# A graph network and routed experts on one core: three items in the counting ring, single banks for both products, later additions, four slots of one-hots

## The chip, the cores and the metric

The kernel runs on one core of a Trainium2 chip. Its engines are called here TensorE (PE in the profile; its weight loads are PEld), VectorE (DVE), ScalarE (ACT), GpSimd (POOL) and SyncE (SP). The metric is the device time of one execution in microseconds. The median of three runs before the change is 1390.24 us.

## The reference, cut to what matters

```
x = x + gnn(layernorm(x), edges)                      # 6250 nodes, 256 wide, 106250 directed edges
    verts_w1 = v @ w1.T + b1                          # 128 wide
    sums = segment_sum(verts_w1[src], dst)            # dst, src = both directions of each edge
    out = v @ w0.T + b0 + pad(sums)
x = x + sum over experts of the chosen one (8, argmax of a softmax): p * (gelu(LN(x) W1 + b1) Wd[e] + bd[e])
```

The edge list is sorted by dst. The change lies in the stage that computes `sums` alone.

## The kernel before, in words

Three stages follow each other: `prepare` (until about 134 us: layernorm, both products), `graph` (until about 772 us), and the feed-forward part with routing and experts.

`graph` turns the sum over edges into matrix products. It counts edges: the nodes are padded to 49 tiles of 128, and three tiles make a **band** of dst nodes, 17 bands in all. For a band the matrix `counts` (source lane x 49 source tiles x 384 dst columns) is built and multiplied with `v1p`, the node vectors in two f16 parts.

How the counts come about:
- A dst **window** is 5 columns; its count matrix is one matmul (L806) of two one-hot matrices, `src_hot` and `col_hot`, that VectorE compares out of codes (L617, L619). VectorE makes them in **groups** (the program says batches) of 8 windows, in a ring of HOTS = 3 slots: `hot(b)` waits until TensorE has done the last item of group b-3.
- A **quad** is 4 windows, so a group is 2 quads and a band is 20 quads or 10 groups. A quad's result goes to PSUM in `win_ps`, whose ring has two entries of two banks. ScalarE reads each entry into `counts` (L725, and L729 for the band's last columns). TensorE may write item n only when item n-2 has been read (`free`).
- The edge list holds both directions but a band counts the source side of all 49 tiles; each pair of tiles outside the band's own is used in both directions. The part of the counts that earlier bands stored in `kept` (L756) comes back turned by a DMA (L574, `turned`, 6 slots), and VectorE adds it to `counts` in **blocks** of up to 4 source tiles (`add(c)`, L628). There are 108 blocks.
- For block c TensorE then waits for the addition (`turn_block`, L830: 12 transposes into a `win_ps` item), multiplies it into the band's own sum (`product`, L815, 8 matmuls, in `dst_ps`, two banks, one per band), and multiplies the turned copy of block c-2, which ScalarE has read (L739), into the sum of its source tiles (`to_sources`, L852, 6 matmuls, in `src_ps`, two banks). VectorE adds `src_ps` to `sumT` (`sum_sources`, L643, for block c-4, behind the addition of c) and `dst_ps` once a band (`sum_band`, L649).
- The band's own square goes through a **diagonal** item (L840, L748) and `add_diagonal` (L634); its product stands behind quad 8.
- New **code tiles** (9 small operations on VectorE, L225 to L233, then a code item L795, L711) are made in bands 1, 2, 3, 5, 7, 8, 10, 11, 13 and 15, on VectorE right behind the band's second group (i = 1), on TensorE behind quad 3.

Every engine runs its own list in order, written out by hand. While the quads of band b+1 are counted, the blocks of band b are worked off. TensorE's place for block c follows from `blocks_upto`. Behind these quads (0 to 19) of band b+1 TensorE turns a block of band b:

```
b: quads                      b: quads
1: 19                         8:  3 6 9 13 16 19
2: 9 19                       9:  2 5 8 11 14 17 19
3: 6 13 19                    10: 2 4 7 9 12 14 17 19
4: 6 13 19                    11: 2 4 6 8 11 13 15 17 19
5: 4 9 14 19                  12: 2 4 6 8 11 13 15 17 19
6: 3 7 11 15 19               13: 1 3 5 7 9 11 13 15 17 19
7: 3 6 9 13 16 19             14: 1 3 5 7 9 10 12 14 16 18 19
```

The 12 blocks of band 15 lie among the 7 quads of the last, one-tile band 16, and that band's own 12 blocks behind everything. Before the change VectorE adds the blocks of a band evenly over the 10 groups, rounded up:

```
upto = BLOCKS_TO[band] + -(-(to - BLOCKS_TO[band]) * (i + 1) // n)
```

Of the kernel before, what the change touches and what calls it, by code (L numbers as in the profile page):

```python
# [4 lines left out]
P = 128  # L5
# [28 lines left out]
HOTS = 3  # L34
# [33 lines left out]
LAG_ADD = 4  # L68
# [50 lines left out]

ITEMS = number_items()  # L120

# [393 lines left out]
def graph(nc, allocators, edge_rows, edges, kept, v1p, unscale, sumT, ident_f, ident_h,  # L515
# [6 lines left out]
    with ExitStack() as ctx:  # L522
# [26 lines left out]
        def halves(n):  # L549

            return win_ps[:, n % 2, :, :].rearrange("p w n -> p (w n)").bitcast(f16)
# [9 lines left out]
        with nc.Fori(0, n_pass) as taken:  # L561
            with nc.Block() as block:
# [27 lines left out]
                def _(dve):  # L590
# [45 lines left out]
                    def sum_sources(c):  # L636
# [6 lines left out]
                        nc.vector.scalar_tensor_tensor(v, src_ps[:, c % 2, 0:n * P], unscale[:, 0:1], v, ALU.mult, ALU.add).then_inc(src_added, 1)  # L643

                    def sum_band(band):
                        wide = tiles_in(band) * P
                        dve.wait_ge(dst_ok, band + 1)
                        v = sumT[:, band * BN:band * BN + wide]
                        nc.vector.scalar_tensor_tensor(v, dst_ps[:, band % 2, 0:wide], unscale[:, 0:1], v, ALU.mult, ALU.add).then_inc(dst_added, 1)  # L649
# [6 lines left out]
                    for i in range(batches_in(0)):  # L656
                        hot(0, i)
                        if i == 1:
                            for q in codes_in(0):
                                code(q)  # L660
# [46 lines left out]
                def _(act):  # L707
                    def read_codes(q):
# [3 lines left out]
                                       win_ps[:, n % 2, :, :].rearrange("p w n -> p (w n)")[:, 0:2 * P].rearrange(  # L712
                                           "p (a w) -> p a w", w=P)).then_inc(item_read, 1)

                    def read_quad(band, i):
# [8 lines left out]
                        if full:  # L724
                            last = nc.scalar.copy(counts[:, band % 2, :, at:at + full * WIN].rearrange("p h (w r) -> p h w r", r=WIN),  # L725
                                                  win_ps[:, n % 2, 0:full, 0:WCOL].rearrange("p w (h r) -> p h w r", r=WIN))
                        if full < whole:
                            at, rest = at + full * WIN, tiles_in(band) * P - at - full * WIN
                            last = nc.scalar.copy(counts[:, band % 2, :, at:at + rest],  # L729
                                                  win_ps[:, n % 2, full, 0:WCOL].rearrange("p (h r) -> p h r", r=WIN)[:, :, 0:rest])  # L730
# [52 lines left out]
                def _(pe):  # L783
                    def free(n):

                        if n >= 2:
                            pe.wait_ge(item_read, n - 1)

                    def turn_codes(q):
# [3 lines left out]
                        to = win_ps[:, n % 2, :, :].rearrange("p w n -> p (w n)")  # L793
# [4 lines left out]
                    def quad(band, i):  # L798
# [5 lines left out]
                        for w in range(min(QUAD_W, windows_in(band) - i * QUAD_W)):  # L804
                            pair, half = (i % BATCH_Q * QUAD_W + w) // PAIR, w % PAIR
                            last = nc.tensor.matmul(win_ps[:, n % 2, w, 0:WCOL], src_hot[:, b % HOTS, pair, :, half],  # L806
# [3 lines left out]
                    def to_band(band, first_tile, n, start, stop):  # L810

                        wide = tiles_in(band) * P
                        for t in range(first_tile, first_tile + n):
                            for part in range(PARTS):
                                last = nc.tensor.matmul(dst_ps[:, band % 2, 0:wide], v1p[:, part, t, :], counts[:, band % 2, t, 0:wide],  # L815
# [28 lines left out]
                    def to_sources(c):  # L844
# [3 lines left out]
                        if c >= 2:  # L848
                            pe.wait_ge(src_added, c - 1)
                        for k in range(nt):  # L850
                            for part in range(PARTS):
                                last = nc.tensor.matmul(src_ps[:, c % 2, 0:n * P], v1p[:, part, band * CT + k, :],  # L852
# [10 lines left out]
                    for band in range(BANDS):  # L863
# [655 lines left out]
```

## Time and profile before

| | |
|---|---|
| median of 3 runs | 1390.24 us (1389.19 to 1390.74) |
| the profiled execution | 1388.18 us, of which the span of instructions is 1386.4 us |
| mean granted clock | 0.952 of full speed |
| TensorE busy | 1158.4 us, 84% |
| VectorE busy | 811.5 us, 59% |
| ScalarE busy | 636.4 us, 46% |
| GpSimd busy | 191.0 us, 14% |

Busy shares are means over three stages with different limits. A timeline row merges instructions of one kind that follow each other: its second number is the time from the first start to the last end, and in brackets stands how long the engine sat idle before it and who released it. Consecutive TensorE operations overlap, so that a row can begin before the one above has ended; the time that a piece takes from TensorE is the distance between starts.

### The profile page before, as it was taken

What the parts mean: (1) busy time and instruction counts of PE and PEld (TensorE: products, weight loads), DVE (VectorE), ACT (ScalarE), POOL (GpSimd) and SP (SyncE); (2) the same over time, 40 slices, a digit from 0 to 9 for tenths busy, and PEclk for the clock granted to TensorE, in tenths of its full rate; (3) what the DMA queues carried; (4) which work ended last, traced back from release to release, by engine and by line L of the source; (5) the groups of instructions that cost most, each with busy time, mean ns of one, the idle gap of its engine ahead of it and who ended that gap; (6) DMA issues with size and microseconds to landing.
All of it is one profiled execution on the core that took longest, in us unless ns stands there. A gap on an engine that the chain in (4) does not pass through costs nothing. (4 is left out here: it accounts for less than half of the span.)

```text
span 1386.4 us, 19322 instructions
## 1 busy us (share of the span) xinstructions
PE 1158.4 (84%) x7143; PEld 773.9 (56%) x7143; DVE 811.5 (59%) x1473; ACT 636.4 (46%) x754; POOL 191.0 (14%) x185
## 2 busy tenths in 40 slices
PE   3895667778888888888899399999999279999996
PEld 1562334445555555555566245555555268888885
DVE  6884988878877766776766434334332843333332
ACT  0231888777776666766655044444543001111110
POOL 2356010000000000000000000000000044444421
PEclk8897899999999999999999699999999689999998
DMA  6123477645664443543342436555332156555520
GB/s 227 47 91 104 153 240 212 159 129 138 149 132 109 109 109 69 109 97 85 83 87 46 156 122 212 185 210 197 118 132 116 46 219 217 182 183 166 183 88 13
DMA packets 255114, 188.09 MB, mean 136 GB/s; under 512 B 154147, under 2 KB 238372, under 8 KB 254896
## 3 DMA queue, kind: packets, MB, share of 16 engines
q1 hardware_dynamic: 191600, 100.36, 26.6%
q0 software_dynamic: 11984, 46.72, 9.8%
q10 hardware_dynamic: 51440, 39.79, 8.7%
q8 instruction: 60, 0.98, 0.3%
q14 instruction: 30, 0.25, 0.1%
HBM read 65.61 MB, written 85.20 MB: 109 GB/s over the span
## 5 line engine op out<-in xcount | busy, mean ns | idle before, releaser
L725 ACT CAST counts<-win_ps 128x980 f16<-128x980 f32 (+1 forms) x311 | 285.8, 978 | 151.0 <-PE win_ps L806 150.8
L806 PE MATMUL win_ps<-col_hot,src_hot 128*128 128x245 f16 x1258 | 185.5, 280 | 58.2 <-ACT counts L725 45.1
L1479 PE MATMUL down<-wd,HT 128*128 x896 | 203.2, 380 | 0.0
L1318 PE MATMUL r_up<-r_xT,w 128*128 128x512 f32 x416 | 196.9, 598 | 0.3 <-ACT r_work L1269 0.3
L619 DVE TENSOR_TENSOR col_hot<-cols,codes 128x1960 f16<-128x1960 f16 x164 | 192.0, 1171 | 0.0
L806 PEld LDWEIGHTS win_ps<-col_hot,src_hot 128*128 128x128 f16 x1258 | 115.7, 100 | 128.7 <-issue 32.7
L1479 PEld LDWEIGHTS down<-wd,HT 128*128 128x128 f32 x896 | 166.6, 191 | 20.5
L815 PE MATMUL dst_ps<-counts,v1p 128*128 128x384 f16 (+1 forms) x914 | 159.8, 316 | 0.6 <-DVE counts L634 0.6
L739 ACT COPY turned_back<-win_ps 128x1536 f16<-128x1536 f16 (+3 forms) x108 | 137.6, 1274 | 33.5 <-PE win_ps L830 26.5
L1456 ACT COPY HT<-e_tps 128x512 f32<-128x512 f32 x56 | 32.8, 587 | 254.5 <-PE e_tps L1467 254.5
L852 PE MATMUL src_ps<-turned_back,v1p 128*128 128x512 f16 (+3 forms) x600 | 140.6, 369 | 0.5 <-DVE sumT L643 0.5
L1269 ACT ACTIVATE r_work<-r_up,b1c 128x512 f32<-128x512 f32 x104 | 71.4, 687 | 140.6 <-PE r_up L1318 140.6
L643 DVE SCALAR_TENSOR_TENSOR sumT<-src_ps,unscale,sumT 128x512 f32<-128x512 f32 (+2 forms) x108 | 77.5, 718 | 87.8 <-PE src_ps L852 87.4
L1138 DVE COPY r_work<-back 128x512 f32<-128x512 f32 x52 | 35.9, 691 | 149.2 <-PE back L1329 149.2
L617 DVE TENSOR_TENSOR src_hot<-lanes,codes 128x1024 f16<-128x1024 f16 x164 | 111.9, 682 | 12.6 <-PE win_ps L806 11.0
L628 DVE TENSOR_TENSOR counts<-counts,turned 128x1536 f16<-128x1536 f16 (+3 forms) x108 | 91.4, 847 | 46.1 <-ACT counts L729 46.1
L1441 DVE TENSOR_TENSOR e_Y<-down,bdr 128x256 f32<-128x256 f32 x56 | 23.8, 424 | 156.4 <-PE down L1479 156.4
L830 PE MATMUL win_ps<-ident_h,counts 128*128 128x128 f16 x1128 | 80.5, 219 | 40.3 <-ACT counts L725 38.0
L815 PEld LDWEIGHTS dst_ps<-counts,v1p 128*128 128x128 f16 x914 | 82.1, 98 | 40.2 <-DVE counts L634 0.9
L1408 POOL DMA_INDIRECT R<-rows,who_read x56 | 54.3, 970 | 360.7 <-SPq L1390 343.9
L1318 PEld LDWEIGHTS r_up<-r_xT,w 128*128 128x128 f32 x416 | 72.2, 192 | 56.5 <-issue 53.7
L830 PEld LDWEIGHTS win_ps<-ident_h,counts 128*128 128x128 f16 x1128 | 67.0, 97 | 62.2 <-issue 54.3
(192 smaller groups left out, 1185.9 us busy)
## 6 DMA issues: line engine op xcount, KB each, us to landing
rows<-r_work SPq DMA_DIRECT2D x26, 1024.0 KB, 4.0
wd<-in_Wd SPq DMA_DIRECT2D x8, 1024.0 KB, 7.3
X<-in_x SPq DMA_DIRECT2D x13, 512.0 KB, 8.0
residual<-X SPq DMA_DIRECT2D x13, 512.0 KB, 2.8
r_work<-residual SPq DMA_DIRECT2D x13, 512.0 KB, 5.1
rows<-r_work SPq DMA_DIRECT2D x13, 512.0 KB, 3.4
kept<-counts ACTq DMA_DIRECT2D x1, 4416.0 KB, 13.7
kept<-counts ACTq DMA_DIRECT2D x1, 4128.0 KB, 13.7
```

Of the source, the lines that this page charges most:

```text
L617: nc.vector.tensor_tensor(src_hot[:, s, :, :, :], lanes1[:, :, :].unsqueeze(1).to_broadcast([P, BATCH // PAIR, P, PAIR]), each(0, P), ALU. ...
L619: nc.vector.tensor_tensor(col_hot[:, s, :, :, :], cols[:, :, :].unsqueeze(1).to_broadcast([P, BATCH // PAIR, WCOL, PAIR]), each(1, WCOL), ...
L628: nc.vector.tensor_tensor(v, v, turned[:, c % FETCHED, 0:n, 0:wide], ALU.add).then_inc(added, 1)
L643: nc.vector.scalar_tensor_tensor(v, src_ps[:, c % 2, 0:n * P], unscale[:, 0:1], v, ALU.mult, ALU.add).then_inc(src_added, 1)
L725: last = nc.scalar.copy(counts[:, band % 2, :, at:at + full * WIN].rearrange("p h (w r) -> p h w r", r=WIN), win_ps[:, n % 2, 0:full, 0:WC ...
L739: nc.scalar.copy(back[:, c % RING, 0:nt, 0:n, :], halves(at)[:, 0:CT * BLOCK * P].rearrange("p (k t l) -> p k t l", k=CT, t=BLOCK)[:, 0:nt ...
L806: last = nc.tensor.matmul(win_ps[:, n % 2, w, 0:WCOL], src_hot[:, b % HOTS, pair, :, half], col_hot[:, b % HOTS, pair, :, half], start=Tru ...
L815: last = nc.tensor.matmul(dst_ps[:, band % 2, 0:wide], v1p[:, part, t, :], counts[:, band % 2, t, 0:wide], start=(start and t == first_til ...
L830: last = nc.tensor.transpose(to[:, k, u, :], counts[:, band % 2, t + u, k * P:(k + 1) * P], ident_h[:, :])
L852: last = nc.tensor.matmul(src_ps[:, c % 2, 0:n * P], v1p[:, part, band * CT + k, :], back[:, c % RING, k, 0:n, :], start=(k == 0 and part ...
L1318: last = nc.tensor.matmul(up[:, j % 2, :], w1[:, k, j * P:(j + 1) * P], xT[:, k, :], start=(k == 0), stop=(k == K1 - 1))
L1479: last = nc.tensor.matmul(down[:, n % 3, 0:D], HT[:, n % 3, j, :], wd[:, j, ds(e * D, D)], start=(j == 0), stop=(j == KH - 1))
```

## The change

Four sizes change: the ring `win_ps` has 3 items (`ITEM_RING`), `dst_ps` and `src_ps` have one bank each, one-hots have 4 slots, and `sum_sources` stands 3 blocks behind the addition. A new table `ADDED_BY` puts the addition of a block that TensorE turns during group d behind the one-hots of group d+3 (`LEAD`). The product of block c in the band's sum now stands behind the turning of block c+1, and `to_sources(c)` waits until the sum of block c-1 is read.

```diff
-HOTS = 3
+HOTS = 4
+LEAD = 3
+ITEM_RING = 3
-LAG_ADD = 4
+LAG_ADD = 3
+def added_by():
+    due = [BATCHES_TO[band + 1] + i // BATCH_Q for band in range(BANDS - 1) for i in range(quads_in(band + 1))
+           for _ in range(blocks_upto(band, i) - (blocks_upto(band, i - 1) if i else BLOCKS_TO[band]))]
+    return [sum(x + LEAD <= b for x in due) for b in range(BATCHES_TO[BANDS])]
+ADDED_BY = added_by()
-        win_ps = pb("win_ps", [P, 2, QUAD_W, 256], f32)
-        dst_ps = pb("dst_ps", [P, 2, 512], f32)
-        src_ps = pb("src_ps", [P, 2, 512], f32)
+        win_ps = pb("win_ps", [P, ITEM_RING, QUAD_W, 256], f32)
+        dst_ps = pb("dst_ps", [P, 512], f32)
+        src_ps = pb("src_ps", [P, 512], f32)
...
@@ VectorE @@
-                    for band in range(BANDS):
-                        c, to = BLOCKS_TO[band], BLOCKS_TO[band + 1]
-                        n = batches_in(band + 1) if band + 1 < BANDS else 0
+                    c = 0
+                    for band in range(-1, BANDS - 1):
+                        n = batches_in(band + 1)
                         for i in range(n):
                             hot(band + 1, i)
                             if i == 1:
                                 for q in codes_in(band + 1):
                                     code(q)
-                            if i == 2 and band:
+                            if band >= 1 and i == min(LEAD, n - 1):
                                 sum_band(band - 1)
-                            if i == 3:
-                                add_diagonal(band)
-                            upto = BLOCKS_TO[band] + -(-(to - BLOCKS_TO[band]) * (i + 1) // n)
-                            while c < upto:
+                            while c < ADDED_BY[BATCHES_TO[band + 1] + i]:
                                 add(c)
                                 behind(c)
                                 c += 1
-                        if n == 0:
-                            sum_band(band - 1)
+                            if band >= 0 and i == min(DIAG_USED // BATCH_Q, n - 1):
+                                add_diagonal(band)
+                    for band in range(BANDS - 2, BANDS):
+                        if band == BANDS - 1:
                             add_diagonal(band)
-                        while c < to:
+                        while c < BLOCKS_TO[band + 1]:
+                            if c == BLOCKS_TO[BANDS - 1] + 1:
+                                sum_band(BANDS - 2)
                             add(c)
                             behind(c)
                             c += 1
@@ TensorE @@
-                        if n >= 2:
-                            pe.wait_ge(item_read, n - 1)
+                        if n >= ITEM_RING:
+                            pe.wait_ge(item_read, n - ITEM_RING + 1)
...
-                        if c >= 2:
-                            pe.wait_ge(src_added, c - 1)
+                        if c:
+                            pe.wait_ge(src_added, c)
...
-                            if parts_left == to - BLOCKS_TO[band] + 1 and band >= 2:
-                                pe.wait_ge(dst_added, band - 1)
+                            if parts_left == to - BLOCKS_TO[band] + 1 and band >= 1:
+                                pe.wait_ge(dst_added, band)
...
                             turn_block(c)
-                            product(BLOCKS[c][1], BLOCKS[c][2])
+                            if c > BLOCKS_TO[band]:
+                                product(BLOCKS[c - 1][1], BLOCKS[c - 1][2])
                             if c >= LAG_BACK:
                                 to_sources(c - LAG_BACK)
```

VectorE's list at the end of band 12's one-hots and the start of band 13's (blocks of bands 11 and 12). The names: `src_hot` and `col_hot` are one group of one-hots, `counts<-counts,turned` is the addition of a block, `sumT<-src_ps` the sum of a source block. Before the change, from the ninth group of band 12 to the second of band 13:

```order
L617 TENSOR_TENSOR src_hot<-lanes,codes 128x1024
L619 TENSOR_TENSOR col_hot<-cols,codes 128x1960
L628 TENSOR_TENSOR counts<-counts,turned 128x384
L643 SCALAR_TENSOR_TENSOR sumT<-src_ps,unscale,sumT 128x512
L617 TENSOR_TENSOR src_hot<-lanes,codes 128x1024
L619 TENSOR_TENSOR col_hot<-cols,codes 128x1960
L617 TENSOR_TENSOR src_hot<-lanes,codes 128x1024
L619 TENSOR_TENSOR col_hot<-cols,codes 128x1960
L628 TENSOR_TENSOR counts<-counts,turned 128x1536
L643 SCALAR_TENSOR_TENSOR sumT<-src_ps,unscale,sumT 128x512
L617 TENSOR_TENSOR src_hot<-lanes,codes 128x1024
L619 TENSOR_TENSOR col_hot<-cols,codes 128x1960
```

And with the change, from the third group of band 13 to its fifth (`sumT<-dst_ps` is `sum_band`; band 13's code tile stands ahead of the first row, behind the second group):

```order
L628 TENSOR_TENSOR src_hot<-lanes,codes 128x1024
L630 TENSOR_TENSOR col_hot<-cols,codes 128x1960
L639 TENSOR_TENSOR counts<-counts,turned 128x384
L654 SCALAR_TENSOR_TENSOR sumT<-src_ps,unscale,sumT 128x512
L628 TENSOR_TENSOR src_hot<-lanes,codes 128x1024
L630 TENSOR_TENSOR col_hot<-cols,codes 128x1960
L660 SCALAR_TENSOR_TENSOR sumT<-dst_ps,unscale,sumT 128x384
L628 TENSOR_TENSOR src_hot<-lanes,codes 128x1024
L630 TENSOR_TENSOR col_hot<-cols,codes 128x1960
L639 TENSOR_TENSOR counts<-counts,turned 128x1536
L654 SCALAR_TENSOR_TENSOR sumT<-src_ps,unscale,sumT 128x512
```

The addition of band 11's last block (128x384) stood behind the ninth group of band 12 and stands now behind the third of band 13. That of band 12's first block stood behind the first group of band 13 and stands now behind the fifth.

TensorE's list over the first quads of band 13. 8 matmuls of L806 are two quads and 4 are one; L840 turns the diagonal, L830 a block, L795 the codes. Before:

```order
L806 MATMUL win_ps<-col_hot,src_hot 128x245 x8
L840 MATMUL win_ps<-ident_h,counts 128x128 x9
L806 MATMUL win_ps<-col_hot,src_hot 128x245 x4
L830 MATMUL win_ps<-ident_h,counts 128x128 x12
L815 MATMUL dst_ps<-counts,v1p 128x384 x8
L852 MATMUL src_ps<-turned_back,v1p 128x512 x6
L806 MATMUL win_ps<-col_hot,src_hot 128x245 x4
L795 MATMUL win_ps<-ident_f,merge 128x128 x2
L806 MATMUL win_ps<-col_hot,src_hot 128x245 x4
L830 MATMUL win_ps<-ident_h,counts 128x128 x12
L815 MATMUL dst_ps<-counts,v1p 128x384 x8
```

And with the change (L813 is the counting, L847 and L837 the turnings, L802 the codes, L859 the product into the sources, L822 that into the band):

```order
L813 MATMUL win_ps<-col_hot,src_hot 128x245 x8
L847 MATMUL win_ps<-ident_h,counts 128x128 x9
L813 MATMUL win_ps<-col_hot,src_hot 128x245 x4
L837 MATMUL win_ps<-ident_h,counts 128x128 x12
L859 MATMUL src_ps<-turned_back,v1p 128x512 x6
L813 MATMUL win_ps<-col_hot,src_hot 128x245 x4
L802 MATMUL win_ps<-ident_f,merge 128x128 x2
L813 MATMUL win_ps<-col_hot,src_hot 128x245 x4
L837 MATMUL win_ps<-ident_h,counts 128x128 x12
L822 MATMUL dst_ps<-counts,v1p 128x384 x8
```

Quads, turnings and source products keep their places. The product into `dst_ps` has left its place behind the band's first turning and follows one block later.

## Rows read from the trace of the kernel before

**Rows 1.** Windows; columns: window, its us, busy us per engine, clock, DMA.
```profile
176.00:199.00 23.00, 14.38 (x95) 8.33 (x96) 21.42 (x32) 19.04 (x23) 2.10 (x2) 0.93 0.81 242
206.00:216.00 10.00, 7.26 (x48) 4.71 (x49) 10.00 (x14) 6.16 (x8) 0.95 (x1) 0.83 0.85 273
312.00:348.00 36.00, 28.44 (x219) 17.74 (x220) 28.12 (x41) 26.14 (x29) 2.10 (x2) 1.00 0.50 133
```

**Rows 2.** Waits of the graph stage, 133 to 770 us: total us, times, longest.
```profile
ACT counts L725 <- PE win_ps L806: 150.8, 113, 3.2
...
DVE counts L628 <- ACT counts L729: 46.1, 15, 5.4
...
PE win_ps L830 <- ACT counts L725: 38.0, 68, 1.0
```

**Rows 3.** Timeline, a round of two quads, band 13: start, us, engine, operation.
```profile
641.13 1.05 PE L806 MATMUL win_ps<-col_hot,src_hot 128*128 128x245 f16 x8
...
641.77 1.85 ACT L725 CAST counts<-win_ps 128x980 f16<-128x980 f32 x2 [1.59 <-PE win_ps L806]
...
642.90 0.83 PE L830 MATMUL win_ps<-ident_h,counts 128*128 128x128 f16 x12 [0.71 <-ACT counts L725]
...
643.56 1.46 PE L815 MATMUL dst_ps<-counts,v1p 128*128 128x384 f16 x8
...
644.86 1.46 PE L852 MATMUL src_ps<-turned_back,v1p 128*128 128x512 f16 x6
...
646.16 1.06 PE L806 MATMUL win_ps<-col_hot,src_hot 128*128 128x245 f16 x8
```

**Rows 4.** Timeline, a round of five quads, ending with row 312.38.
```profile
304.71 0.83 PE L830 MATMUL win_ps<-ident_h,counts 128*128 128x128 f16 x12 [0.27 <-ACT counts L725]
...
307.98 1.05 PE L806 MATMUL win_ps<-col_hot,src_hot 128*128 128x245 f16 x8
...
308.62 0.69 DVE L617 TENSOR_TENSOR src_hot<-lanes,codes 128x1024 f16<-128x1024 f16 x1 [3.32 <-PE win_ps L806]
...
312.38 0.66 PE L830 MATMUL win_ps<-ident_h,counts 128*128 128x128 f16 x9 [0.69 <-ACT counts L725]
```

**Rows 5.** Timeline, one-hots, an addition and the turning that waited for it.
```profile
324.65 0.68 DVE L617 TENSOR_TENSOR src_hot<-lanes,codes 128x1024 f16<-128x1024 f16 x1
...
326.34 0.95 DVE L628 TENSOR_TENSOR counts<-counts,turned 128x1536 f16<-128x1536 f16 x1
...
327.42 0.83 PE L830 MATMUL win_ps<-ident_h,counts 128*128 128x128 f16 x12 [0.36 <-DVE counts L628]
```

**Rows 6.** Timeline of VectorE, first row of a code tile and next addition.
```profile
658.28 0.28 DVE L225 TENSOR_SCALAR merge<-rows,first 128x128 int32<-128x128 int32 x1
...
661.11 0.95 DVE L628 TENSOR_TENSOR counts<-counts,turned 128x1536 f16<-128x1536 f16 x1
```

**Rows 7.** Lines: the reading of a diagonal item.
```profile
L748 ACT COPY diag<-win_ps 128x1152 f16<-128x1152 f16 x16 | 17.9, 1119 | 0.0
```

**Rows 8.** Timeline, a code item and the next item on TensorE.
```profile
354.89 0.41 PE L795 MATMUL win_ps<-ident_f,merge 128*128 128x128 f32 x2 [0.34 <-ACT counts L725]
...
355.77 0.83 PE L830 MATMUL win_ps<-ident_h,counts 128*128 128x128 f16 x12 [0.47 <-ACT counts L725]
```

**Rows 9.** Timeline, the first two turnings on TensorE.
```profile
198.97 0.66 PE L830 MATMUL win_ps<-ident_h,counts 128*128 128x128 f16 x9 [0.69 <-ACT counts L725]
...
214.38 0.83 PE L830 MATMUL win_ps<-ident_h,counts 128*128 128x128 f16 x12
```

**Rows 10.** Timeline of the last band.
```profile
756.83 0.59 PE L852 MATMUL src_ps<-turned_back,v1p 128*128 128x512 f16 x2
...
757.46 0.75 DVE L643 SCALAR_TENSOR_TENSOR sumT<-src_ps,unscale,sumT 128x512 f32<-128x512 f32 x1
...
766.27 2.52 DVE L643 SCALAR_TENSOR_TENSOR sumT<-src_ps,unscale,sumT 128x512 f32<-128x512 f32 x3 [0.35 <-PE src_ps L852]
...
767.17 0.59 PE L852 MATMUL src_ps<-turned_back,v1p 128*128 128x512 f16 x2 [0.50 <-DVE sumT L643]
```

More of the change, by code:

```diff
@@ L549, in halves @@
         def halves(n):
-            return win_ps[:, n % 2, :, :].rearrange("p w n -> p (w n)").bitcast(f16)
+            return win_ps[:, n % ITEM_RING, :, :].rearrange("p w n -> p (w n)").bitcast(f16)
         n_pass = nc.alloc_registers("n_pass", engines=mybir.ALL_ENGINES)
@@ L648, in sum_band @@
                         v = sumT[:, band * BN:band * BN + wide]
-                        nc.vector.scalar_tensor_tensor(v, dst_ps[:, band % 2, 0:wide], unscale[:, 0:1], v, ALU.mult, ALU.add).then_inc(dst_added, 1)
+                        nc.vector.scalar_tensor_tensor(v, dst_ps[:, 0:wide], unscale[:, 0:1], v, ALU.mult, ALU.add).then_inc(dst_added, 1)
                     def behind(c):
@@ L725, in read_quad @@
                             last = nc.scalar.copy(counts[:, band % 2, :, at:at + full * WIN].rearrange("p h (w r) -> p h w r", r=WIN),
-                                                  win_ps[:, n % 2, 0:full, 0:WCOL].rearrange("p w (h r) -> p h w r", r=WIN))
+                                                  win_ps[:, n % ITEM_RING, 0:full, 0:WCOL].rearrange("p w (h r) -> p h w r", r=WIN))
                         if full < whole:
@@ L729, in read_quad @@
                             last = nc.scalar.copy(counts[:, band % 2, :, at:at + rest],
-                                                  win_ps[:, n % 2, full, 0:WCOL].rearrange("p (h r) -> p h r", r=WIN)[:, :, 0:rest])
+                                                  win_ps[:, n % ITEM_RING, full, 0:WCOL].rearrange("p (h r) -> p h r", r=WIN)[:, :, 0:rest])
                         last.then_inc(item_read, 1)
@@ L792, in turn_codes @@
                         free(n)
-                        to = win_ps[:, n % 2, :, :].rearrange("p w n -> p (w n)")
+                        to = win_ps[:, n % ITEM_RING, :, :].rearrange("p w n -> p (w n)")
                         for k in range(2):
@@ L805, in quad @@
                             pair, half = (i % BATCH_Q * QUAD_W + w) // PAIR, w % PAIR
-                            last = nc.tensor.matmul(win_ps[:, n % 2, w, 0:WCOL], src_hot[:, b % HOTS, pair, :, half],
+                            last = nc.tensor.matmul(win_ps[:, n % ITEM_RING, w, 0:WCOL], src_hot[:, b % HOTS, pair, :, half],
                                                     col_hot[:, b % HOTS, pair, :, half], start=True, stop=True)
@@ L814, in to_band @@
                             for part in range(PARTS):
-                                last = nc.tensor.matmul(dst_ps[:, band % 2, 0:wide], v1p[:, part, t, :], counts[:, band % 2, t, 0:wide],
+                                last = nc.tensor.matmul(dst_ps[:, 0:wide], v1p[:, part, t, :], counts[:, band % 2, t, 0:wide],
                                                         start=(start and t == first_tile and part == 0),
@@ L847, in to_sources @@
                         pe.wait_ge(item_read, ITEMS["block", c] + 1)
-                        if c >= 2:
-                            pe.wait_ge(src_added, c - 1)
+                        if c:
+                            pe.wait_ge(src_added, c)
                         for k in range(nt):
                             for part in range(PARTS):
-                                last = nc.tensor.matmul(src_ps[:, c % 2, 0:n * P], v1p[:, part, band * CT + k, :],
+                                last = nc.tensor.matmul(src_ps[:, 0:n * P], v1p[:, part, band * CT + k, :],
                                                         back[:, c % RING, k, 0:n, :],
@@ L898, in _ @@
                             turn_diagonal(band)
-                            diagonal()
                         while c < to:
@@ L902, in _ @@
                             c += 1
+                        if to > BLOCKS_TO[band]:
+                            product(BLOCKS[to - 1][1], BLOCKS[to - 1][2])
+                        if n == 0:
+                            diagonal()
                     for c in range(len(BLOCKS) - LAG_BACK, len(BLOCKS)):
```

9 lines of the change are left out of this document (2 added, 7 removed).

## The prediction

> **What bounds the kernel now.** The change touches the graph stage alone, about 134 to 772 us of the 1386.4 us span. I read its windows first: in 312 to 348 us TensorE is busy 79%, VectorE 78% and ScalarE 73% [rows 1]. No engine is full. Next the waits: TensorE waits 38.0 us ahead of turned blocks for ScalarE's reading, ScalarE 150.8 us for TensorE's quads, VectorE 46.1 us for a band's last columns ahead of an addition [rows 2]. TensorE and ScalarE take turns. The timelines show how, and I count in **rounds**: from the start of one block's turning to the next, with k quads between.
>
> The fixed part of a round is 3.26 us of TensorE: 0.66 turning, 1.30 product into the band, 1.30 into the sources (distances of starts) [rows 3]. Then the quads. ScalarE starts to read the first 0.64 us after TensorE starts it, and TensorE may use the entry again 1.13 us after that: 1.77 us for k = 2, the round is 5.03 [rows 3]. Each further quad costs one reading, 0.88 us: k = 5 gives 3.26 + 1.77 + 3 x 0.88 = 7.67, and the trace has 7.67 from turning to turning [rows 4]. A quad itself takes TensorE 0.44 us (eight matmuls, 1.05 us with the tail of the last, are 0.11 each) [rows 3], so a round of one quad costs 3.26 + 0.44, with no wait. Rounds explain this stage, and the change must be judged on them.
>
> **Three items in the ring.** With a third entry the item after quad m needs the reading of quad m-2 alone. For k = 2 the turning can follow at 0.88 and not 1.77, for k above 2 at 0.88(k-1): each round would be about 0.88 us shorter. This is the gain on offer.
>
> **Later additions.** A turning waits for the addition of its block. The addition of a block that is turned in group d now stands behind the one-hots of group d+3. These need the slot of group d-1 (four slots), so they cannot start before TensorE has finished the last quad of group d-1. Before, the addition stood behind the one-hots of group d or an earlier one, whose slot of three was free since group d-3 at the latest. So a new chain opens: from the start of the last quad of d-1, 0.64 us to VectorE's start (308.62 for a quad started at 307.98) [rows 4], 1.69 us one-hots, 1.08 us from the addition's start to the turning's [rows 5]. That is 3.41 us, while TensorE has one or two further quads to do, 0.44 to 1.77 us.
>
> Let m be the number of quads of the round up to the end of group d-1. With m = 0 group d-1 was finished before the round's fixed work, which covers the chain, and the gain is had. Otherwise the wait after the 3.26 us is 3.41 for m = 1, 3.85 for m = 2 (one quad more), and 1.69 more for every two further: 5.10, 5.54, 6.79, 7.23, 8.92 for m = 3, 4, 5, 6, 8. Against the quads' cost before (k = 2, 3, 4, 5, 6, 7, 10: 1.77, 2.65, 3.53, 4.40, 5.28, 6.16, 8.80). The places of the blocks give 83 rounds for bands 2 to 14:
>
> ```
> k, m    rounds   each   sum
> 2, 0    26      -0.89  -23.1
> 1, 0     2       0       0
> 2, 1    12      +1.64  +19.7
> 3, 1    11      +0.76   +8.4
> 3, 2    11      +1.20  +13.2
> 4, 2     9      +0.32   +2.9
> 5 to 10 12      +0.26 to +1.14 but twice +0.12   +7.8
> ```
>
> Sum **+28.9 us**. The rounds of band 13 gain, those of 7 to 12 lose.
>
> Corrections, each against what the rounds held before:
> - Diagonal items: ScalarE reads one in 1.12 us [rows 7], about 1.05 in a row with others. In bands 2 to 12 it now lies in the wait: 11 x -1.05 = **-11.6**. Bands 13 and 14: 0.
> - Code items: 0.88 us each on TensorE before [rows 8], hidden in four bands now, nearly kept in three: **-3.8**.
> - The diagonal's product (0.98 us by 6 of the 8 matmuls of 1.30) filled a wait before. Where rounds have m = 0 or end behind it, it costs: about **+2.0**.
> - Code tiles on VectorE take 2.83 us [rows 6], behind the second group of a band. The additions of the previous band's last blocks now stand behind them: four times in full (blocks of bands 3, 5, 8, 9), 0.6 in band 6, and 1.65 each in 11 and 13, where a round of 4.15 us leaves 1.2 of the 2.83 free: **+15.1**. Before, these additions stood ahead of the codes. The bound below is 0, if slack I do not see covers them, the bound above 7 x 2.83 = 19.8.
> - In the first rounds of bands 3, 4 and 5 `sum_band` and `add_diagonal` lie in the chain: 3 x 1.5 = **+4.5**.
> - What VectorE's blocking cost before goes. The first two turnings lie 15.41 us apart [rows 9]; turning and product 1.48, ten quads 8.80, diagonal 1.05 and codes 0.88 are 12.2, and VectorE was busy 10.00 of 10 us there [rows 1]. With three groups of that band and its codes already made I get 11.95 (five groups 8.45, `sum_band` 0.53, diagonal 0.68, addition 1.08, 1.2 of waits for items). 3.5 less, of which 0.9 is in the list already, and 1.4 of the 1.58 us that VectorE idled in 176 to 199 us [rows 1]: **-4.0**. I take a like stall in band 4, whose one-hot groups have a code tile too, at two thirds of 2.6: **-1.7**.
>
> Together +29.4. The band-16 quads save one wait of a diagonal, **-0.8**.
>
> **Single banks.** For the band's sum: the sum stands behind the band's fourth group, the first product of the next band at its second turning; several microseconds lie between, cost 0. For the sources: the product of c waits until the sum of c-1 is read. Between two of them lie turning and product, 1.96 us, and the sum needs about 0.2 to start, 0.75 to run and 0.15 back: hidden in full blocks. In the last band the blocks are one tile deep. There a source product starts every 1.10 us; now it is serial, 0.63 us to the sum's start (756.83 to 757.46) and 0.90 from there to the next product (766.27 to 767.17) [rows 10], 1.53. Eleven steps give 11 x 0.43 = 4.7, with the start of the run at most 0.6 more: **+5.3**. The Trainium skill (Perfetto Trace Analysis, Matmuls) says that independent groups should rotate through banks so that one's evacuation overlaps the next one's matmuls. By that rule the time would be that of the rival on the source bank. The trace before has two banks in use and cannot show it; in the rows less than 1.1 us of other work lies between products in the last band alone.
>
> Sum: 29.4 - 0.8 + 5.3 = **+34 us**. The profiled execution took 1388.2 us; against it 1422; it lies 2 us below the median, so I say **1424 us**. Each term is good to about a third; the largest doubt is in the code tiles and in how long rounds line up.
>
> **The rivals.**
> - *The additions come in time and the ring pays* (faster). The point that decides is the start of the one-hots ahead of an addition: if it lies 2.77 us (1.69 + 1.08) or more ahead of TensorE's arrival, nothing is late. Then 38 rounds of two quads and 43 longer ones gain 0.88 each, 71 us, diagonals and codes 15 more; product, tail and bands in which VectorE is full (its 17 us of one-hots a band beside 2.83 of codes) give back about 20: 1325 us. For it: the waits on ScalarE are real. Against it: the slot arithmetic has no slack, and VectorE waited for exactly this event at 308.62 [rows 4]. Chance 0.07.
> - *Nothing in the end*: the gains of rounds 2, 0 and of the diagonals equal the losses, if the codes and the long rounds cost nothing: 1390 to 1400. Chance 0.05.
> - *The one source bank binds everywhere* (slower): if VectorE, held up ahead of one-hots, came to a sum only after the next turning and product, each of the 84 blocks of bands 1 to 14 would pay the 1.1 us of start, sum and return: 92 us more, 1516. Against it: the sum follows its addition at once in VectorE's list, and TensorE has 1.96 us of work behind that addition. Chance 0.02.
> - *The clock falls as well* (slower still). In 206 to 216 us TensorE had waits of about 1 us between its pairs of quads and was granted 0.83 of 2.4 GHz [rows 1]: a third of these 10 us ran at 1.2 GHz, 1.7 us lost. With waits of 2 to 3 us in every round of bands 2 to 12 this may come once a band: 10 x 1.7 more, 1441. Against it: in 312 to 348 us TensorE idled 21% and the clock stayed 1.00 [rows 1]. The Trainium skill (TensorE: Matmul & The Clock Gate, A second HAM failure mode: psum-queue depth-cycling) tells of short idles between groups of matmuls that make the clock swing; the rows have it only in the bands with one or two blocks. Chance 0.10.
>
> **How the numbers follow.** My forecast has 0.76 (1408 to 1436 is its own range), the rivals 0.07, 0.05, 0.02 and 0.10. The range reaches down to 1404, since half of the code and long-round terms may be hidden, and up to 1441. A measurement tells about 0.2%, 2.8 us, from no change. Faster is the first rival and a little of the second, 0.08; same 0.02; slower 0.90.
>
> **What would show it.** In the profile after, TensorE's waits ahead of turned blocks should be put down to VectorE's additions, some 50 times and mostly 1 us or more each, and those on ScalarE should have nearly gone. VectorE should wait for quads ahead of one-hots in most groups. Rounds 2, 0 should take 4.15 us, rounds 2, 1 6.67, rounds 3, 2 7.11, and source products in the last band should start 1.53 us apart. Wrong is the prediction if the waits on additions are few: then the time is near 1325.

## The result and the profile after

| | before | after |
|---|---|---|
| median | 1390.49 us | 1455.51 us (1454.74 to 1456.56) |
| profiled span | 1386.4 us | 1453.0 us |
| mean granted clock | 0.952 | 0.933 |

The ratio is 1.0466 [1.045, 1.0483]: 65 us slower, where the prediction said 34 (1404 to 1441). Nearly all of it lies in the graph stage: its last product ends at 834.6 us in place of 769.0, 65.6 us later. The windows after the change (window, its length, busy us of TensorE, its loads, VectorE, ScalarE, GpSimd, granted clock, DMA), over the stage and around 340 us:

```profile
157.00:837.00 680.00, 523.29 (x3984) 335.59 (x3984) 465.67 (x641) 422.63 (x443) 12.38 (x10) 0.95 0.45 112
330.00:350.00 20.00, 13.46 (x90) 8.04 (x87) 14.43 (x25) 10.75 (x14) 2.60 (x2) 0.83 0.69 194
```

The stage before the change, in the same columns:

```profile
157.00:770.00 613.00, 504.70 (x3986) 319.71 (x3984) 459.44 (x636) 427.17 (x442) 10.79 (x10) 0.99 0.51 124
```

TensorE's clock over the stage is 0.95 in place of 0.99. Summed over the trace's clock record TensorE ran at 1.2 GHz for 71.7 us of the stage (from 157 us to its last product), before for 10.2. The waits of the stage (who waited, for whom: us in total, times, longest), to set beside [rows 2]:

```profile
ACT counts L732 <- PE win_ps L813: 151.2, 95, 5.4
...
DVE src_hot L628 <- PE win_ps L813: 128.1, 60, 5.4
PE win_ps L837 <- DVE counts L639: 119.1, 60, 7.8
...
DVE sumT L654 <- PE src_ps L859: 44.7, 46, 3.4
...
PE win_ps L837 <- ACT counts L732: 1.4, 3, 0.5
```

The 38.0 us ahead of turned blocks for ScalarE are 1.4 now, and 119.1 us of waiting for VectorE's additions stand in their place, 60 times, 2 us each. VectorE in turn waits 128.1 us for TensorE's quads ahead of `src_hot`: the slot of group d-1. For the single source bank TensorE waits 1.7 us in all, 3 times. A round of three quads, m = 1, shows the whole chain:

```profile
550.12 0.84 PE L837 MATMUL win_ps<-ident_h,counts 128*128 128x128 f16 x12 [2.30 <-DVE counts L639]
...
553.40 1.50 PE L813 MATMUL win_ps<-col_hot,src_hot 128*128 128x245 f16 x12
...
554.04 0.69 DVE L628 TENSOR_TENSOR src_hot<-lanes,codes 128x1024 f16<-128x1024 f16 x1 [3.32 <-PE win_ps L813]
...
555.74 0.95 DVE L639 TENSOR_TENSOR counts<-counts,turned 128x1536 f16<-128x1536 f16 x1
...
556.75 0.84 PE L837 MATMUL win_ps<-ident_h,counts 128*128 128x128 f16 x12 [1.85 <-DVE counts L639]
```

From the quads' start at 553.40 it is 0.64 us to VectorE's one-hots, 1.70 to the addition, 1.01 to the turning, with TensorE idle for 1.85; the round takes 6.63 us. A regular round of two quads with m = 0 has no wait:

```profile
692.48 0.83 PE L837 MATMUL win_ps<-ident_h,counts 128*128 128x128 f16 x12
...
696.63 0.83 PE L837 MATMUL win_ps<-ident_h,counts 128*128 128x128 f16 x12
```

It takes 4.15 us (before 5.03, [rows 3]). And the last band has its source products 1.53 us apart, in series with the sums (before 1.10, [rows 10]):

```profile
817.70 0.59 PE L859 MATMUL src_ps<-turned_back,v1p 128*128 128x512 f16 x2 [0.27 <-ACT turned_back L746]
...
818.33 0.75 DVE L654 SCALAR_TENSOR_TENSOR sumT<-src_ps,unscale,sumT 128x512 f32<-128x512 f32 x1 [0.44 <-PE src_ps L859]
...
819.23 0.59 PE L859 MATMUL src_ps<-turned_back,v1p 128*128 128x512 f16 x2 [0.27 <-ACT turned_back L746]
```

From the sum's start to the next product it is 0.90 us, as forecast. The brackets put TensorE's last wait down to ScalarE's copy of the turned block; that the single bank sets the distance is shown by the run with two banks below.

What the prediction's sum left out, and had only as a rival, is in this piece, the last block of band 5:

```profile
328.53 0.69 DVE L628 TENSOR_TENSOR src_hot<-lanes,codes 128x1024 f16<-128x1024 f16 x1 [4.98 <-PE win_ps L813]
...
330.23 0.28 DVE L236 TENSOR_SCALAR merge<-rows,first 128x128 int32<-128x128 int32 x1
...
333.06 0.69 DVE L628 TENSOR_TENSOR src_hot<-lanes,codes 128x1024 f16<-128x1024 f16 x1
...
334.75 0.75 DVE L639 TENSOR_TENSOR counts<-counts,turned 128x1152 f16<-128x1152 f16 x1
...
335.56 1.14 PE L837 MATMUL win_ps<-ident_h,counts 128*128 128x128 f16 x9 [4.84 <-DVE counts L639]
...
336.50 2.77 PE L822 MATMUL dst_ps<-counts,v1p 128*128 128x384 f16 x8
...
339.06 1.98 PE L859 MATMUL src_ps<-turned_back,v1p 128*128 128x512 f16 x6
```

VectorE starts one-hots at 328.53, then come nine operations of a code tile, one-hots again at 333.06 and the addition at 334.75. TensorE waits 4.84 us, and then its eight product matmuls take 2.77 us and the six for the sources start 2.56 after them, where 1.30 was the distance before [rows 3]. The clock record has 1.2 GHz from 333.3 to 340.1 us: the clock fell within the wait and came back 4.5 us after it. The stage has 16 such falls, and each begins within or right behind an idle time of TensorE of 1.87 us or longer; most idle times of about 2 us have no fall behind them. The time that each band's counting took, from one band's last columns to the next (bands 1 to 15):

```
before 19.2 22.8 26.2 26.7 28.7 31.9 35.6 37.5 35.9 43.0 44.6 46.6 46.2 51.2 53.8
after  18.5 19.7 30.4 31.4 36.8 38.5 41.5 42.1 44.6 52.5 48.9 51.4 49.2 45.0 57.5
```

Bands 1 and 2 gain, where VectorE had been the limit; in the interval to band 14, where blocks of band 13 are worked off and every round has m = 0, 6 us are gained. All others lose.

The starts of the turnings divide the 65.6 us of the stage:

| | measured | forecast |
|---|---|---|
| ahead of the first turning | +2.6 | 0 |
| from there to the last turning of band 14 (the 83 rounds of the prediction) | +55.5 | +29.4 |
| from there to the last product | +7.5 | +4.5 |

In 62 of the 83 rounds the clock stayed up throughout. Together they lie 0.9 us below the times that the prediction's arithmetic of k and m gives for them (3.26 plus the quads' term, without its corrections). The other 21 have a stretch at 1.2 GHz, 66.8 us in all, and lie 35.6 us above it.

### The profile page after: what moved, and what is told of

It reads as the page before. It is cut to its first block and busy times, and to the rows that moved or that the text cites. A ratio compares the mean times of both kernels' runs of the same rounds, so it can differ in the third digit from the quotient of the medians.

```text
span 1453.0 us, 19326 instructions
## 1 busy us (share of the span) xinstructions
PE 1176.2 (81%) x7143; PEld 790.1 (54%) x7143; DVE 815.4 (56%) x1473; ACT 631.1 (43%) x754; POOL 192.4 (13%) x185
## 5 line engine op out<-in xcount | busy, mean ns | idle before, releaser
L813 PE MATMUL win_ps<-col_hot,src_hot 128*128 128x245 f16 x1258 | 179.3, 279 | 31.7 <-ACT counts L732 18.8
L628 DVE TENSOR_TENSOR src_hot<-lanes,codes 128x1024 f16<-128x1024 f16 x164 | 113.0, 689 | 130.8 <-PE win_ps L813 128.1
L837 PE MATMUL win_ps<-ident_h,counts 128*128 128x128 f16 x1128 | 86.9, 229 | 122.1 <-DVE counts L639 119.1
L1490 PEld LDWEIGHTS down<-wd,HT 128*128 128x128 f32 x896 | 167.4, 192 | 20.8
L822 PE MATMUL dst_ps<-counts,v1p 128*128 128x384 f16 (+1 forms) x914 | 173.5, 335 | 0.1
L813 PEld LDWEIGHTS win_ps<-col_hot,src_hot 128*128 128x128 f16 x1258 | 118.1, 100 | 92.2 <-DVE col_hot L630 20.6
L859 PE MATMUL src_ps<-turned_back,v1p 128*128 128x512 f16 (+3 forms) x600 | 146.1, 380 | 4.3 <-ACT turned_back L746 2.7
L837 PEld LDWEIGHTS win_ps<-ident_h,counts 128*128 128x128 f16 x1128 | 71.3, 102 | 143.7 <-DVE counts L639 137.3
L1467 ACT COPY HT<-e_tps 128x512 f32<-128x512 f32 x56 | 32.8, 585 | 256.1 <-PE e_tps L1478 256.1
L822 PEld LDWEIGHTS dst_ps<-counts,v1p 128*128 128x128 f16 x914 | 87.6, 104 | 50.7 <-issue 12.7
L859 PEld LDWEIGHTS src_ps<-turned_back,v1p 128*128 128x128 f16 x600 | 58.5, 101 | 63.3 <-issue 10.9
```

Of the source, the lines that this page charges most:

```text
L628: nc.vector.tensor_tensor(src_hot[:, s, :, :, :], lanes1[:, :, :].unsqueeze(1).to_broadcast([P, BATCH // PAIR, P, PAIR]), each(0, P), ALU. ...
L813: last = nc.tensor.matmul(win_ps[:, n % ITEM_RING, w, 0:WCOL], src_hot[:, b % HOTS, pair, :, half], col_hot[:, b % HOTS, pair, :, half], s ...
L822: last = nc.tensor.matmul(dst_ps[:, 0:wide], v1p[:, part, t, :], counts[:, band % 2, t, 0:wide], start=(start and t == first_tile and part ...
L837: last = nc.tensor.transpose(to[:, k, u, :], counts[:, band % 2, t + u, k * P:(k + 1) * P], ident_h[:, :])
L859: last = nc.tensor.matmul(src_ps[:, 0:n * P], v1p[:, part, band * CT + k, :], back[:, c % RING, k, 0:n, :], start=(k == 0 and part == 0), ...
L1490: last = nc.tensor.matmul(down[:, n % 3, 0:D], HT[:, n % 3, j, :], wd[:, j, ds(e * D, D)], start=(j == 0), stop=(j == KH - 1))
```

## The experiments

Twelve kernels, each against the kernel before on the same chip; times are medians, and ratios are to the kernel before, with a 95% interval. Not all ran on the same chip, and a kernel before had 1389.0 to 1392.8 us beside them, so that differences of 2 or 3 us between experiments mean little. Unless said otherwise an edit is made to the changed kernel, 1455.5 us.

**LEAD = 2.**

```diff
-LEAD = 3
+LEAD = 2
```

> LEAD = 2: the addition of a block turned in group d stands behind the one-hots of group d+2, whose slot was free since group d-2. Theory A (the additions come too late, and the idle engine then loses its clock): the chain has 3.7 us or more of other work over it nearly everywhere, TensorE's waits on additions fall from 119 us to under 15 us, the half-rate stretches of the graph stage fall back to a few, and the third ring item pays: 1325 to 1345 us. Theory B (the single banks or the ring cost the time): stays at 1440 to 1460 us.

Measured 1347.96 us, ratio 0.9687 [0.9671, 0.9704]; 20.5 us of the stage at 1.2 GHz. One digit moves 107 us and turns the loss into a gain of 3.1%. The single banks and the ring of three are the same in both, so theory B is out. Theory A is right in kind and 3 us too low. The wait for the slot has nearly gone, from 128.1 us, and TensorE still waits 27.0 us for additions, where under 15 were expected:

```profile
DVE src_hot L628 <- PE win_ps L813: 3.3, 5, 1.6
```

**A fifth slot.**

```diff
-HOTS = 4
+HOTS = 5
-FETCHED = 6
+FETCHED = 5
```

> Additions stay where the change put them, but one-hots have a fifth slot (turned blocks get 5 slots in place of 6 to make room), so that group d+3 needs the slot of group d-2. Theory A: what counts is the slot and not the place in the list, so this is worth as much as LEAD = 2: 1325 to 1350 us. Rival: the place in the list itself is too late (VectorE has too much ahead of an addition): 1420 us or more.

Measured 1354.48 us, 0.9735 [0.9718, 0.9752]. With the additions exactly where the change put them, the slot (and the smaller ring of turned blocks that makes room for it) is worth 101 us; the time lies 4 us above the expectation's range. Here too the wait for the slot has gone:

```profile
DVE src_hot L628 <- PE win_ps L813: 6.5, 4, 2.0
```

The rival is out. TensorE waits 32.8 us for additions, and 30.7 us of the stage are at 1.2 GHz.

**Filled waits.** In `turn_block`, for the 55 blocks with m above 0, with `DUMMIES = 24` (the function that lists them in `LATE` is left out):

```diff
-                        pe.wait_ge(added, c + 1)
                         free(at)
+                        if c in LATE:
+                            for x in range(DUMMIES):
+                                nc.tensor.transpose(to[:, x % 3, x % BLOCK, :], ident_h[:, :], ident_h[:, :])
+                        pe.wait_ge(added, c + 1)
```

> The change with 24 more transposes (1.33 us at full clock) into the free ring item ahead of the wait for the addition, in the 55 blocks with m above 0 only; they are overwritten. Theory A (about 30 us of the 65 us are TensorE at half clock): the waits are filled, the clock stays up, and the time falls to 1425 to 1438 us although TensorE does more. Rival (the part that I missed is waiting, not clock): 1455 to 1470 us.

Measured 1434.72 us, 1.0316 [1.0296, 1.0336]. 1320 more matmuls make the kernel 21 us faster, within theory A's range. The stage's window:

```profile
157.00:818.00 661.00, 574.79 (x5298) 398.04 (x5295) 465.22 (x643) 422.88 (x442) 12.37 (x10) 0.99 0.47 116
```

The clock is 0.99, 17.1 us at 1.2 GHz in place of 71.7. The waits are not gone, they are filled (a turning, the filling of the next round behind its quads, L852, and the turning that it stands ahead of):

```profile
312.74 0.84 PE L856 MATMUL win_ps<-ident_h,counts 128*128 128x128 f16 x12 [0.55 <-DVE counts L655]
...
319.45 1.51 PE L852 MATMUL win_ps<-ident_h 128*128 128x128 f16 x24 [0.60 <-ACT counts L748]
...
323.69 0.68 PE L856 MATMUL win_ps<-ident_h,counts 128*128 128x128 f16 x9 [2.72 <-DVE counts L655]
```

The filling ends at 320.96 and the turning starts at 323.69: this wait, with a code tile ahead of the addition, is longer than the filling by 2.7 us, and such places are where some of the 17.1 us can come from. The second filling gives each block as many transposes as its wait should hold (its list made from k and m, `FILLERS.get(c, 0)` in place of 24):

> As the run with 24 extra transposes, but with as many in each block as its wait by the round arithmetic holds (less 0.4 us), so that no round gets longer and the early bands are filled too. If the clock is the whole of what the prediction missed (31 us), half-rate time in the graph stage falls below 14 us and the time to 1424 to 1430 us. If the clock is worth only the 21 us that the first filling gave: 1432 to 1437 us, with half-rate time below 17 us all the same.

Measured 1442.23 us, 1.0374 [1.0355, 1.0392], with 34.1 us at 1.2 GHz; neither expectation held.

```profile
157.00:826.00 669.00, 587.11 (x5376) 405.97 (x5376) 465.96 (x643) 423.21 (x443) 12.38 (x10) 0.97 0.46 114
```

This filling puts 14 in place of 24 transposes into the rounds of four quads, and the clock fell more often. That those three kernels differ in time as they differ in clock speaks for the clock: 71.7, 34.1 and 17.1 us at half rate, 1455.5, 1442.2 and 1434.7 us, 0.35 and 0.38 us lost against them for each more at 1.2 GHz. What the filling itself costs is in these two figures, so they are rather low than high. Pairs of equal rounds give a price without it. The first two rows are the turnings that open and end band 8's last round (three quads, m = 1) in the changed kernel, and the next two are the same turnings in the run with the codes behind the additions (below), where the clock stayed up:

```profile
453.02 1.46 PE L837 MATMUL win_ps<-ident_h,counts 128*128 128x128 f16 x12 [5.12 <-DVE counts L639]
...
461.15 0.84 PE L837 MATMUL win_ps<-ident_h,counts 128*128 128x128 f16 x12 [2.19 <-DVE counts L639]
```

```profile
448.92 0.84 PE L837 MATMUL win_ps<-ident_h,counts 128*128 128x128 f16 x12 [2.30 <-DVE counts L639]
...
455.56 0.84 PE L837 MATMUL win_ps<-ident_h,counts 128*128 128x128 f16 x12 [2.19 <-DVE counts L639]
```

That round takes 8.13 us (453.02 to 461.15) with 3.1 us at 1.2 GHz, and 6.63 us without: 0.48 us for each. It can be less: the round from 305.5 us has 3.4 us at 1.2 GHz and lies only 0.33 us above the arithmetic.

**The PSUM part undone**: `ITEM_RING = 2`, `dst_ps` and `src_ps` with two banks and their waits as before; additions, four slots, LAG_ADD and the product's place one block later stay.

> The change with its PSUM part undone: ring of 2 items and double banks for both products; late additions, four one-hot slots, LAG_ADD 3 stay. Theory A: rounds with m = 0 go back from 4.15 to 5.03 us (26 rounds, +23 us), diagonals and codes cost a little again, the last band gets its 5 us back: 1465 to 1480 us. Theory B (single banks cost): below 1450 us.

Measured 1480.95 us (1473.83 to 1485.44), 1.0652 [1.062, 1.0684]. That is 1 us above theory A's range, with runs 11.6 us apart. The late additions (with all else that stays) cost 90 us, and ring and banks together give 25 of them back. TensorE waits only 79.2 us for additions here, 54 times, since it arrives later, held up by ScalarE's reading (47.6 us ahead of quads). The profiled run, the fastest of the four, has 78.5 us of the stage at 1.2 GHz, so the clock is part of these 90 us too.

**Codes behind the additions.** In VectorE's list of a band's second group the code tile is moved behind the loop of additions.

> The change with one move: in the second group of a band VectorE makes the code tile behind the additions and not ahead of them. The prediction gave this place +15.1 us without the clock. If that term is right: 1455.5 - 11 to 15 for the waits and up to 4 more for the clock, 1436 to 1444 us, and TensorE's longest waits on additions (4.7 to 5.1 us around 335, 453 and 505 us) are 2.8 us shorter. Rival (what follows the codes then waits instead): above 1450 us.

Measured 1449.63 us, 1.0419 [1.0391, 1.0447]: 6 us, half of what was expected and in neither range. Blocks turned in the previous band's last group (quads 18 and 19) are added behind the third group, and that still comes behind the codes; only those of the group ahead of it are freed. The trace shows both. The four rounds that are freed took 9.90, 9.46, 5.73 and 5.73 us (from 443.1, 495.7, 602.4 and 696.6 us), 8.8 us more than 7.08, 6.63, 4.16 and 4.16 here. The rounds behind the last two took 3.83 us each and take 4.90 and 5.31 here, 2.6 us lost again. The wait of 4.84 us at 335 us stayed as long.

> LEAD = 2 with the code tiles behind the additions. With LEAD = 2 TensorE still waits 27 us on additions, with waits up to 6.1 us. If these are the code tiles: 1334 to 1342 us against 1348. Rival (they are the long rounds of the early bands, VectorE being full there): 1345 to 1350 us.

Measured 1340.70 us, 0.9634 [0.961, 0.9657], as expected, 7 us less than LEAD = 2; the longest wait for an addition fell from 6.1 to 3.3 us.

**Two source banks in the last band**, with LEAD = 2: the second bank of ring entry 0 serves odd blocks of band 16, and `to_sources(c)` waits for the sum of c-2 there.

> LEAD = 2, and in the last band the odd blocks' source products go to a bank of the counting ring that is free by then, so that there are two banks again for the 12 small blocks. The single bank's price was put at 5.3 us: source products start 1.1 us apart in place of 1.53, and the time is 1343 to 1344 us. Rival (the series is hidden by something that ends later): 1348 us.

Measured 1343.28 us, 0.9659 [0.9637, 0.9681]: 4.7 us less than LEAD = 2 by the medians, 3.9 by the ratios, whose intervals overlap. The trace settles it: from the last turning of band 15 to the last product it is 23.0 us in place of 26.9, 3.9 us less. The source products start 1.10 and 1.35 us apart in turn, and not 1.10 throughout as expected.

**LEAD = 1.**

> LEAD = 1: the addition stands behind the one-hots of group d+1. If only the slot arithmetic matters, the rest of the waits on additions goes: 1335 to 1345 us. If VectorE is then held up ahead of the one-hots by the sums of source blocks (they wait for TensorE's product two blocks on), as before the change, TensorE waits for one-hots and for additions of a band that is not counted: 1350 to 1370 us.

Measured 1330.32 us, 0.9564 [0.9538, 0.9589], below the expectation's lower line. The waits with LEAD = 2 and then with LEAD = 1:

```profile
DVE sumT L654 <- PE src_ps L859: 68.1, 63, 3.4
...
DVE sumT L660 <- PE dst_ps L822: 33.0, 14, 4.0
...
PE win_ps L837 <- DVE counts L639: 27.0, 21, 6.1
```

```profile
DVE sumT L654 <- PE src_ps L859: 72.9, 67, 3.4
...
DVE sumT L660 <- PE dst_ps L822: 18.4, 10, 3.1
PE win_ps L837 <- DVE counts L639: 15.4, 16, 2.6
```

VectorE is held up by TensorE's source products about as long in both (68.1 and 72.9 us). The wait that the kernel before had on VectorE for a band's last columns ahead of an addition, 46.1 us [rows 2], is in neither: one group of delay is enough to take it away. What LEAD = 1 has over LEAD = 2 is the shorter waits in the other two rows, and 6.8 us at 1.2 GHz in place of 20.5.

> LEAD = 1 with three slots of one-hots. If what decides is slots less lead (the slot that the one-hots ahead of an addition need), this is like LEAD = 2 with four slots, 1348 us, and like LEAD = 3 with five, 1354 us: 1343 to 1355 us. Rival (only the place of the addition in the list counts): 1330 us.

Measured 1331.68 us, 0.9583 [0.9567, 0.9598], within the interval of four slots, as the rival had it. The expectation fell: slots less lead is 2 here, as in LEAD = 2 and in the five slots (1348 and 1354 us). With the slot two groups off, the place in the list decides too: each further group ahead of an addition is 1.7 us of VectorE's time, and a code tile may come ahead of it. By how much each of the two counts was not separated.

**The pieces together.** LEAD = 1, codes behind the additions, two source banks in the last band.

> LEAD = 1, code tiles behind the additions, and two banks for the source products of the last band. Alone LEAD = 1 gave 1330.3 us; the tail gave 4.7 us and the codes 7.3 us beside LEAD = 2. With LEAD = 1 the additions hardly wait for codes any more, so the codes give 0 to 3 us and the tail 4.7 us: 1322 to 1326 us. Rival (the pieces overlap): 1330 us.

Measured 1352.95 us, 0.9734 [0.9718, 0.9751]: 23 us worse than LEAD = 1 alone. VectorE around the second group of band 7:

```profile
335.50 1.17 DVE L636 TENSOR_TENSOR col_hot<-cols,codes 128x1960 f16<-128x1960 f16 x1
...
340.45 0.62 DVE L666 SCALAR_TENSOR_TENSOR sumT<-dst_ps,unscale,sumT 128x384 f32<-128x384 f32 x1 [3.78 <-PE dst_ps L828]
...
340.99 0.28 DVE L236 TENSOR_SCALAR merge<-rows,first 128x128 int32<-128x128 int32 x1
...
343.82 0.69 DVE L634 TENSOR_TENSOR src_hot<-lanes,codes 128x1024 f16<-128x1024 f16 x1
...
343.96 0.44 PE L808 MATMUL win_ps<-ident_f,merge 128*128 128x128 f32 x2 [0.54 <-DVE merge L244]
```

`sum_band` follows LEAD, so it now stood in the second group, at 340.45, where it waits for the band's last product, and the codes behind it. They end at 343.8; TensorE's code item waits for them, if only 0.54 us, and the next one-hots begin only then. What grows is TensorE's waiting for additions, from the 15.4 us of LEAD = 1:

```profile
PE win_ps L843 <- DVE counts L645: 28.3, 18, 3.9
```

And the clock falls again: 44.4 us of the stage at 1.2 GHz, with LEAD = 1 alone 6.8. At 0.38 us for each that would be 14 of the 23 us, an estimate. The last kernel keeps the second bank, takes the codes back and puts `sum_band` behind the fourth group (the bank's lines are left out):

```diff
-LEAD = 3
+LEAD = 1
-                            if band >= 1 and i == min(LEAD, n - 1):
+                            if band >= 1 and i == (3 if n > 4 else 1):
...
```

> LEAD = 1 with the codes left ahead of the additions, two source banks for the last band, and sum_band behind the fourth group again and not behind the second. In the run called best the codes came behind sum_band, which waits for the band's last product, and the time rose to 1353 us. If that order is the whole cause, this kernel has LEAD = 1's 1330.3 us less the tail's 4.7 us, 1325 to 1327 us, and up to 3 us less where VectorE waited 18.4 us for the band's sum: 1322 to 1327 us. If the tail's bank does the harm together with LEAD = 1: above 1340 us.

Measured **1324.47 us** (1323.69 to 1326.94), 0.9531 [0.9506, 0.9556], faster than both kernels, 64.5 us under the kernel before on the same chip, and within the expectation. The second bank does no harm, then. Codes and `sum_band` moved at once, so which of the two moves did the harm in the run before was not separated. TensorE is busy 492 of these 551 us, at full clock but for 3.4 us:

```profile
157.00:708.00 551.00, 492.25 (x3988) 322.69 (x3985) 461.23 (x643) 418.11 (x444) 13.25 (x10) 1.00 0.57 138
```

## Why the prediction was wrong, and what of it held

1. *Rounds explain the stage*: held. The arithmetic of k and m gave 4.15, 6.67 and 7.11 us; the trace has 4.15, 6.63 and 7.08 in regular rounds, and over the 62 rounds of full clock the sum is off by 0.9 us.
2. *The chain from the slot of group d-1*: held, and it is the cause of the sign. TensorE's wait for an addition was seen 60 times. LEAD = 2 and the fifth slot take the chain away by different means, and both bring over 100 us.
3. *The gain on offer from three items*: held. It is in the kernels without the chain, and the rival "the ring pays" named 1325 us for an edit that was not the one made. That the best kernel has 1324 us is chance: it has other places for the additions and a second bank at the end.
4. *Single banks*: held. The last band's 1.53 us are there, and a second bank there brings 3.9 us. The stretch from the last turning of band 15 to the last product takes 6.9 us more than before, where 5.3 were forecast. Full blocks pay nearly nothing. The rival on the source bank did not happen: TensorE waited 1.7 us in all for sums of sources.
5. *Code tiles, +15.1*: held where it can be read. Two rounds were to lose 2.83 us and two 1.65; they lose 2.8, 2.8 and twice 1.58. Band 6, put at 0.6, loses 0.2. The two other rounds with the full price (the last blocks of bands 3 and 5) also have a fallen clock, so that 3.2 and 4.3 us above the arithmetic hold both. The move that was to test the term frees only the first four.
6. *The clock* is **the step that failed**. The sum was made at 2.4 GHz throughout, and the fall was a rival with chance 0.10 and 17 us, on the ground that TensorE idled 21% in 312 to 348 us without losing it. In the kernel after it idles 23% in the stage's mean, but in waits for additions of 2 us in the mean and up to 7.8, and 61.5 us more run at 1.2 GHz. The rival had the right kind and too small a size. The price has two sources. By the filling it is 0.38 us for each, 23 us, an estimate that reaches somewhat beyond the 54.6 us which the first filling took away for 20.8. By the rounds, the 21 with a fallen clock lie 35.6 us above the arithmetic, and the code tiles account for 11 of that in four of them, if each costs its 2.83; the 24 us left are the clock and whatever else was mis-sized in these rounds. The Trainium skill (TensorE: Matmul & The Clock Gate, A second HAM failure mode: psum-queue depth-cycling) tells that short idles between groups of matmuls, from cycling through PSUM, make the clock swing and cost throughput. By that rule, taken over to idles that wait for additions, the clock should have fallen in many rounds, and the trace agrees, with 71.7 us at the lower level; the kernel before, with short idles of its own and 10.2 us, does not.

34 and 23 are 57 of the 65 us. Of the 8 left, 2.6 lie ahead of the first turning and 3.0 behind the last turning of band 14, half of these in the single bank's stretch. The rest is in the bands between, within what the clock's price leaves open.

## What to carry to other kernels

An operation that is moved back in an engine's hand-written list inherits every wait ahead of it. Ask of each instruction there which slot it needs and when the other engine lets go of it, and count the chain in the shortest round, not the mean one. Price waits of TensorE at its clock as well: here waits of 2 us in the mean brought some 23 us (an estimate) on top of themselves, and a cheap test is to fill them with work that is thrown away. And read regular rounds with and without a fallen clock apart: that tells an arithmetic that is wrong from one that is right at another clock.

## What was not expected of the hardware

TensorE with 1320 additional matmuls finished 21 us earlier, since it kept 2.4 GHz (17.1 us at 1.2 GHz in place of 71.7). Before the change it had idled 108 of the 613 us from 157 to 770, in waits of mostly under 1 us, and kept 2.4 GHz for all but 10.2 us.
